# The second normalisation's chain of small VectorE operations at other places of a step

**Profiler page.** The page is one execution under the profiler, slowest core; times in us unless marked ns, Lnnn a source line. Parts: engine busy times, 40 slices in busy tenths (PEclk is TensorE's granted clock), DMA queues, the critical chain, the costliest instruction groups (busy, mean ns, idle before and its releaser), DMA issues.

```text
span 458.6 us, 8285 instructions
## 1 busy us (share of the span) xinstructions
PE 373.8 (82%) x2653; PEld 323.1 (70%) x2653; DVE 355.7 (78%) x1370; ACT 267.0 (58%) x814; POOL 193.1 (42%) x211
## 2 busy tenths in 40 slices
PE   2678999999999999999999999988266467999300
PEld 0557889998998998998998998877164334888300
DVE  3767898899989989999989889976576673566176
ACT  1448798887887887877887886873010002443004
POOL 3028775833632642652553444442100017774500
PEclk9679999999999999999999999999759959999855
DMA  9894000000000000000000000000099006440053
GB/s 189 275 326 95 1 1 1 2 1 1 1 2 1 1 2 1 1 1 1 1 2 1 1 1 2 1 1 2 16 289 294 1 4 50 48 29 19 2 181 91
DMA packets 34298, 22.27 MB, mean 49 GB/s; under 512 B 15528, under 2 KB 31288, under 8 KB 34128
## 3 DMA queue, kind: packets, MB, share of 16 engines
q1 hardware_dynamic: 32016, 19.89, 16.1%
q0 software_dynamic: 1280, 1.67, 4.1%
q10 hardware_dynamic: 960, 0.20, 0.2%
HBM read 17.16 MB, written 5.57 MB: 50 GB/s over the span
## 4 chain that ended last, share of the span: by engine, by line
PE 47%; DVE 26%; ACT 15%; issue 5%; DMA 4%; SPq 1%; POOL 1%; POOLq 0%; ACTq 0%; DVEq 0%
PE banks L706 10%; PE banks L708 9%; PE banks L707 9%; ACT S L576 7%; PE banks L747 5%; PE banks L920 5%; ACT pT L589 4%; PE banks L908 4%; DVE kT L1079 4%; DVE pT L1079 3%; ACT u_r L601 3%; DVE S L1074 2%; DMA xr<-in_L_attn_x_dram 2%; PE banks L867 2%; DVE nw L959 2%
## 5 line engine op out<-in xcount | busy, mean ns | idle before, releaser
L484 POOL TENSOR_TENSOR S<-S,rowinv 128x512 f32<-128x512 f32 x64 | 93.8, 1468 | 131.9 <-DVE rowinv L1101 131.8
L576 ACT ACTIVATE S<-S,rowmin 128x128 f32<-128x128 f32 (+1 forms) x256 | 113.7, 448 | 39.2 <-DVE rowmin L1074 39.2
L1074 DVE CUSTOM_DVE_ANT_0 S<-banks,bias_sb 128x128 f32<-128x128 f32 (+1 forms) x256 | 75.9, 352 | 17.0 <-PE banks L708 16.9
L1079 DVE TENSOR_TENSOR pT<-banks,pT 128x512 fp32r<-128x512 f32 x96 | 65.6, 684 | 6.4 <-ACT pT L589 5.0
L747 PE MATMUL banks<-ident,S 128*128 128x128 f32 x384 | 57.6, 272 | 2.3 <-DVE pT L1079 1.6
L589 ACT ACTIVATE pT<-banks 128x512 fp32r<-128x512 f32 x96 | 56.2, 585 | 3.5 <-PE banks L747 3.5
L647 ACT ACTIVATE gT<-banks,b_sb 128x320 f32<-128x320 f32 x32 | 16.9, 527 | 68.3 <-PE banks L908 68.0
L576 ACT ACTIVATION_READ_ACCUMULATOR S<-S,rowmin 128x1 f32 x256 | 49.1, 192 | 0.0
L706 PE MATMUL banks<-pT,h_r 128*128 128x512 f32 (+1 forms) x128 | 43.9, 343 | 4.9 <-DVE pT L1079 2.8
L747 PEld LDWEIGHTS banks<-ident,S 128*128 128x128 f32 x384 | 44.2, 139 | 3.6 <-DVE pT L1079 2.3
L1079 DVE TENSOR_TENSOR kT<-banks,kT 128x512 fp32r<-128x512 f32 x64 | 42.8, 684 | 4.1 <-ACT kT L617 3.9
(11 more groups left out here) (218 smaller groups left out, 874.8 us busy)
## 6 DMA issues: line engine op xcount, KB each, us to landing
mod<-mod_dram SPq DMA_DIRECT2D x1, 2304.0 KB, 10.5
bias_sb<-band_dram SPq DMA_DIRECT2D x1, 2048.0 KB, 10.4
w_sb<-in_L_ffn_W_dram SPq DMA_DIRECT2D x1, 2048.0 KB, 13.5
y_got<-ye_dram SPq DMA_DIRECT2D x4, 512.0 KB, 5.5
ye_dram<-zeros SPq DMA_DIRECT2D x1, 1024.0 KB, 13.7
h_dram<-hn SPq DMA_DIRECT2D x1, 1024.0 KB, 7.2
ye_dram<-hn SPq DMA_DIRECT2D x1, 1024.0 KB, 9.4
out_dram<-out_sb SPq DMA_DIRECT2D x4, 256.0 KB, 2.3
```

Source lines behind the costliest of these rows:

```text
L484: t_(part, part, rowinv[:, r, HG * k:HG * k + HG].unsqueeze(2) .to_broadcast([P, HG, hi - lo]), op=ALU.mult).then_inc(normed, 1)
L576: nc.scalar.activation(part, part, ACT.Exp, scale=-1.0, bias=rowmin[:, r, k:k + 1], accum_out=rowsum[:, r, k:k + 1]).then_inc(expd, 1)
L1074: v.tensor_tensor_reduce(out=dst, in0=src, in1=row, scale=-1.0, scalar=3e38, op0=ALU.add, op1=ALU.min, accum_out=rowmin[:, r, col:col + 1] ...
L1079: return v.tensor_tensor(dst, src, high.bitcast(f32), op=ALU.subtract)
```

**Timings so far.**

| what | value |
|---|---|
| time, median of 3 runs (lowest to highest) | 460.67 us (460.23 to 460.69) |
| the profiled execution's own time | 460.33 us |
| its span | 458.6 us |
| granted clock, mean over the span | 0.926 |
| PE busy | 373.8 us (82%) |
| DVE busy | 355.7 us (78%) |
| ACT busy | 267.0 us (58%) |
| POOL busy | 193.1 us (42%) |

**Task.**

```python
h = _layernorm(x, axis=-1) * (1 + ca) + sa
x = x + ga * _L0_attn_ref(h, ...)            # scores, softmax, weighted sum, projection
h = _layernorm(x, axis=-1) * (1 + cb) + sb   # the second normalisation
x = x + gb * _L0_ffn_ref(h, ...)
```

**Change tried.** The links, their number, order and operations stay. What moves is the place at which each is issued. Before, places 0 to 9 of step 2 held links 0 to 9 and places 0 to 5 of step 3 held links 10 to 15. After, the places have other names, and a table says which link stands where: step 2 holds links 0 to 8, step 3 links 9 to 15. The place behind `t_low(2)`, ahead of the `kT` subtractions, is gone; one between `u_low(0)` and `t_low(0)` is new.

```diff
-            PLACES = 10
+            PLACES = (None, None, {0: 0, 1: 1, 2: 2, 3: 3, 4: 4, 7: 5, 9: 6, 10: 7, 11: 8},
+                      {0: 9, 1: 10, 2: 11, 3: 12, 4: 13, 5: 14, 7: 15})
...
-                k = PLACES * (at % NHG - 2) + place
-                if at % NHG < 2 or w_at(at) < 2 or k >= LN2_STEPS:
+                if at % NHG < 2 or w_at(at) < 2 or place not in PLACES[at % NHG]:
                     return
-                b = w - 2
+                k, b = PLACES[at % NHG][place], w - 2
...
                 ln2(at, w, 2)
                 u_low(0)
+                ln2(at, w, 3)
                 t_low(0)
-                ln2(at, w, 3)
+                ln2(at, w, 4)
                 inverse(0)
-                ln2(at, w, 4)
+                ln2(at, w, 5)
                 u_low(1)
                 t_low(1)
...
-                ln2(at, w, 5)
+                ln2(at, w, 7)
                 inverse(1)
...
                 t_low(2)
-                ln2(at, w, 6)
                 if has(at, 0):
                     for k in range(2):
                         dve.wait_ge(k_high, 2 * m + k + 1)
...
                         low(part[LO], banks[:, KU[k], :], part[HI]).then_inc(k_copied, 1)
-                        ln2(at, w, 7 + k)
+                        ln2(at, w, 9 + k)
                 else:
-                    ln2(at, w, 7)
-                    ln2(at, w, 8)
-                ln2(at, w, 9)
+                    ln2(at, w, 9)
+                    ln2(at, w, 10)
+                ln2(at, w, 11)
```

**After the run.** Change in run time: -0.84%.

| | before | after |
|---|---|---|
| time, median (lowest to highest) | 460.67 us (459.63 to 463.22, 7 runs) | 457.50 us (456.50 to 459.00, 7 runs) |
| the profiled execution's own time | 460.33 us | 456.85 us |
| its span | 458.6 us | 455.1 us |
| PE busy / DVE busy | 373.8 / 355.7 us | 374.3 / 350.5 us |

The ratio after to before is 0.9916, 95% interval 0.9893 to 0.9939: between 2.8 and 4.9 us faster. (The ratios in this text come from all runs of both kernels. They are near the quotient of the two medians, here 0.9931, but not the same.) The forecast was 457.3 us, in a range of 456.3 to 459.2.

The account below looks back on a forecast made before the run. PE was taken to bound the attention stage, idle only in two waits for DVE. About 0.6 us at each of six steps, 3.6 us off 460.7, less a little for two moved links, gave 457.3 us, range 456.3 to 459.2.

Parts of the forecast that it names:

- PE is full and waits only here: Attention stage: PE idle 0.65 us in the 27 us around one collision, 0.64 us of it two waits for DVE.
- six meetings: Steps 10, 14, ..., 30, where step 2 has both links and Pool's multiplication: 6 x 0.6 = 3.6 us off 460.7.
- the link ends where Pool ends: Link 6 stands still until Pool's 1,024 columns end; moved behind the first `kT` subtraction, it still meets Pool's last 0.3 us.
- about 0.6 us each time: Gain forecast at each of six steps from moving link 6 behind the first `kT` subtraction and shortening PE's two waits.
- the second `kT` subtraction: On DVE after link 6: forecast to start near 248.95 us, 0.57 us earlier, with everything after about 0.58 us earlier.
- the first wait: PE's 0.35 us wait for a `kT` subtraction on DVE, forecast to go wholly.
- the second wait: PE's 0.29 us wait for the biased scores from DVE; 0.23 to 0.29 us of it forecast to go.
- a small cost: Links moved ahead of `t_low(0)` and `inverse(0)`: a little taken off the 3.6 us gain, giving 457.3 us.
- The way to the other side: Two moved links delay ACT and Pool (3.2 us), link 6 gives back 1.8 us: 462.1 us; chance of slower 0.03.

**Why the prediction was right in size and wrong in what made it up.**

**The main cause.** One link of the second normalisation's chain (link 6, an operation of DVE on 128x2 that takes 0.16 us) was issued while Pool multiplied 1,024 columns and stood still until Pool was done: it took 1.25 us, six times. Behind it waited DVE's `kT` subtractions and bias operations, and PE for them. With those six multiplications of Pool's cut to 32 columns (the other columns stay unnormalised) and DVE's order as before, the same link takes 0.15 us, the attention stage (measured between two of Pool's multiplications that enclose all six cases, the same two in every kernel) falls from 196.23 to 190.76 us and the time to 455.8 us. The change brought 4.30 us of these 5.47. With that link alone put back into the changed kernel, 2.78 us of the 4.30 are lost again. The rest comes from other links that the change moved, above all link 9, which left the queue ahead of the bias operations.

**Right: that PE is full and waits only here.** The prediction held PE to be what bounds the attention stage, with 0.64 us of idle time behind each of the six multiplications of Pool that the chain runs into. Before the change PE's waits in that stage were six for a `kT` subtraction (2.1 us in all) and six for the biased scores (1.7 us), and no others. Its recorded idle time fell from 3.85 to 0.89 us, and the stage got 4.30 us shorter.

**Right: six meetings, and that the link ends where Pool ends.** At its new place, behind the first subtraction, it is issued 0.34 us ahead of Pool's end (forecast: 0.3 us) and takes 0.36 us. The Trainium skill says this in "SBUF — State Buffer", section "Who interferes with whom": a DVE instruction with two SBUF inputs contends with a Pool instruction that reads SBUF, and whichever comes second is blocked to the end of the first. The trace of the kernel before agrees: the link ends at 247.68 + 1.25 = 248.93 us, Pool at 248.91.

**Wrong: that all of the gain, "about 0.6 us each time", is link 6's.** Moved alone, link 6 gives 2.87 us in six meetings, 0.48 us each; put back alone it costs 0.46 us each. The forecast read the gain off the second `kT` subtraction, which was to start 0.57 us earlier, and took all that follows to come as much earlier. With link 6 moved alone that subtraction starts 1.60 us after ACT's first `kT` copy, the event that releases DVE, where it was 2.26, so 0.66 us earlier, but the bias operation comes 1.39 us after it and not 1.19. A third link now stands behind both subtractions: the one that had stood between them, where it held the second up by only 0.07 us. That leaves 0.46 us.

**Wrong: how the gain falls on PE's two waits.** The forecast took the first wait to be worth its recorded 0.35 us, and 0.23 to 0.29 us of the second to go. The first wait went, but by the starts of the matmuls it had cost 0.60 us, and PE comes to the second wait 0.58 us earlier (it starts the transposes ahead of that wait 2.95 us after ACT's first copy where it was 3.53). The matmul behind the second wait starts 3.70 us after that copy where it was 4.42. That is 0.72 us earlier, so the second wait gave 0.14 us, and 0.15 us of its recorded 0.29 are left.

**Wrong: that nothing else in the change gives time.** Link 9 of the chain left that same queue, ahead of the bias operations, for the next step, where DVE has idle time (0.31 us ahead of its third group of bias operations): moved alone it gives 1.14 us of the stage, 0.19 us each. The forecast had this in its number without naming it, since it took the queue behind the subtractions to keep its length, and it keeps it only because link 9 leaves. The two links moved ahead of `t_low(0)` and `inverse(0)` (links 3 and 4 in step 2) were booked as a small cost. The kernel with only link 6 put back differs from the one before by them and by link 9, and its stage is 1.52 us shorter; less link 9's 1.14 us, 0.38 us are a gain of theirs, not a cost. From the other side, the change as a whole against link 6 moved alone, it is 1.43 - 1.14 = 0.29 us. They were not moved alone, and why they gain is not shown. The timelines show that Pool's 1,024 columns start 0.31 us ahead of ACT's first `kT` copy with those two moves and 0.24 us ahead of it without, so that Pool's end, and what stood still for it, comes 0.07 us sooner; 6 x 0.07 is 0.42 us, which fits.

**The sum.** 0.47 + 0.19 + 0.06 = 0.72 us each, times six is 4.3 us, where 3.6 us were forecast. The medians differ by 3.2 us and the interval of the ratio allows 2.8 to 4.9 us. That the median came within 0.2 us of the forecast is thus partly luck. The gain at each meeting was forecast too small, and part of it does not show in the whole time: outside the stage the profiled execution after was 0.8 us longer (166.4 against 166.0 us behind it, 96.8 against 96.4 ahead of it), and these parts vary by more than that between kernels with the same order there (168.1 us behind the stage in the kernel with link 6 behind both subtractions).

**The way to the other side** that the prediction named, two moved links delaying ACT and Pool by 3.2 us, did not happen: with them the stage is 0.3 to 0.4 us shorter. But a move of this kind can lose. With a link of one tensor input issued beside Pool's 1,024 columns and four links behind the subtractions the kernel took 463.5 us, ratio 1.0048 to the kernel before.

**What to carry to other kernels.**

Small SBUF-to-SBUF operations on DVE, such as the two kinds measured here, are cheap only while Pool is idle: issued beside a running Pool instruction, one on two elements costs what is left of that instruction, and all that stands behind it waits too. Then count the rest of the queue too: between the operation that releases DVE and the one that PE waits for, each dependent link costs 0.18 to 0.20 us, wherever it stands behind the last subtraction, so moving a link within that stretch gains nothing (a kernel in which no link met Pool, but three stood behind the subtractions, had the same stage, 191.93 us, as the changed one, in which a link lost 0.2 us to Pool and two stood there). Price such a change by the whole lag, from release to the awaited result, and not by the first operation that comes earlier. On PE, take what a wait costs from the starts of the matmuls and not from the recorded idle time.

**What the runs showed of the hardware.**

An operation on DVE with one tensor input can stand still as well, not only one with two: `TENSOR_SCALAR` on 128x2 int32, SBUF to SBUF, took 1.09 us beside Pool's 1,024 columns and 0.16 us elsewhere. A `TENSOR_TENSOR` of 128x512 with one operand in PSUM took 0.69 us within the same Pool instruction and 0.68 us without. Whether a one-input operation that cannot take a two-port mode (below) would also wait, no run here shows. The Trainium skill, "SBUF — State Buffer", section "Who interferes with whom", lists `tensor_scalar` in a two-port mode among what contends, and "VectorE: DVE Perf Modes", section "What auto-detection actually checks", lets an operation with a single source take the mode `2×_2P` where source and destination are in SBUF and the outermost dimension longer than one is even in both, or equal. By that rule two int32 elements are enough, and the trace agrees with its 1.09 us; which mode the operation ran in is not recorded.

At a granted clock of 1.00 a matmul of 128x512 starts 0.23 us after the one ahead of it in full flow and is recorded at 0.39 to 0.40 us; one that starts after a wait was recorded at 0.47 to 0.50 us, and the next starts 0.30 to 0.35 us behind it. So 0.17 us of a wait do not show as idle time. In the stage the change saved 2.96 us of recorded idle time and 1.34 us beside it.
